# A depthwise strided convolution on TensorE: from two 128x64 tiles a strip to eight 64x32 tiles a pair of strips

## The chip, the cores and the metric
The kernel runs on all eight cores of one Trainium2 chip (trn2), one image of the batch on each. The metric is the device time in microseconds of the slowest core. The five engines of a core are named TensorE (PE in the rows), VectorE (DVE), ScalarE (ACT), GpSimd (POOL) and SyncE (SP), the last of which issues all DMAs.

## What is computed
Input x is [8, 512, 128, 128] in float32. Cut to what matters:

```python
x = conv(sx, w_down, stride 2, pad 1, groups=256)   # 2 channels in, 1 out, 3x3 taps: [8,256,64,64]
xx = x[0]                                           # image 0 alone, needed on every core
labels = kmeans(minmax_normalised(xx), K=8, 10 iterations)      # clusters of the 256 channels
v5 = mean of x over the channels of each cluster    # [b,8,64,64], clusters sorted by a variance
mu, var = gmm_fit(v5, 2 components, 10 EM iterations)           # per image
gate = sigmoid(mu ordered by var, dot w_conv)[cluster of the channel]
x1 = bilinear_up_x2(repeat(gate*x + x, 2 channels) * w_up) + sx
y = relu6(w_guide @ mean(x1)); y = w_fuse @ y
out = x1 + relu6((y - bn_mean) * inv_std * bn_gamma + bn_beta)
```

## The kernel before
Every core convolves two images: the reference image (image 0, `x_ref`), from which all derive the clusters, and its own (`x_own`). A step g is a strip: image g // 16, s = g // 2 % 8 (16 input rows, 8 output rows), t = g % 2 (which 128 of the 256 output channels). A strip's input is [128 partitions, 2 halves i, 17 rows, 128]; it sits in one of XBUF = 5 buffers `xin`. The 128 partitions of half i are 64 groups of two input channels, so half i gives 64 output channels.

**A tap on TensorE.** `conv_unit` (line 787) does one tap of one strip: for each half i one matmul with a 128x64 matrix (`taps`, two entries a column, built by `diagonals`, line 456) into PSUM partitions 64i to 64i+63. The two halves are different column tiles of the array. The moving operand takes every second column and row of `xin` (504 or 512 elements). A float32 matmul is two records in the trace.

**Shared taps.** Of the nine taps, 3 or 4 (`SHARE`, lines 48 to 50) are done on VectorE (`half_tap`, line 1141) on a product that ScalarE made (`multiply`, line 610); one or two more (`POOL_SHARE`) are products of ScalarE (`multiply_for_pool`, line 629) added by GpSimd (`add_taps`, line 556). The last unit of a shared strip is a matmul of that sum with the selection matrix (line 804). Four own strips have none shared.

**PSUM.** `conv_sum(g)` is bank 0 or 3 by g % 2. The first unit of strip g waits until strip g-2 was evacuated by `take_ref` (line 670) or `take_own` (line 694) on ScalarE, so one strip is evacuated while the next is computed.

**Order on TensorE.** `reference_image` (line 936) puts, behind each strip's units, two grams (`gram_product`, line 929: 128x256 and 128x128 products of transposed chunks) and two turns (`turn`, line 918: transposes of a chunk) of earlier strips. The first turn waits for all constants (`setup_in`, line 948). `k_means` (line 971) then alternates small products with VectorE's chain (12 rounds); behind eleven of them it puts KM_UNITS = 3 units of the own image (line 998), 3 ahead of the first round (KM_FIRST) and GRAM_UNITS = 1 twice in the tail of the reference image. VectorE does KM_TAPS = 2 half taps in each round (line 1293). Whatever is left of the own image follows (line 1000) with the cluster means (`cluster_means`, line 845: one 128x32 matmul a strip, in four column tiles), whose last one increments `wide_ps`. The mixture (ten EM iterations) starts there, and the outputs follow it.

**Order on SyncE.** Strips 0 to XBUF-1 are issued first, with 240 KB of constants behind strip 1 and the other four set-up transfers behind strip XBUF-1 (lines 485 to 492). Strip g then waits until strip g-XBUF was convolved (`conv_ps`), its last row copied for the strip below (`halo`, GpSimd, line 542), and, in the own image, its inputs summed by ScalarE (`sums_done`, `sum_inputs`, line 649). The residual (x again) and the output use one ring of 19 slots after that.

```python
 794  if g >= 2:
 796      pe.wait_ge(conv_done, g - 1)
 811      mm = pe.matmul(dst[:, :, 1:] if kx == 0 else dst, taps[:, 2 * t + i, tap, :],
                         tap_input(g, i, ky, kx), start=n == 0, stop=last)
```

Of the kernel before, what the change touches and what calls it, by code (L numbers as in the profile page):

```python
# [33 lines left out]
G = P // 2  # L34
# [5 lines left out]
ADDED_TAPS = ((1, 2), (2, 1), (2, 2), (0, 2), (0, 0))  # L40
PE_TAPS = ((0, 1), (1, 0), (2, 0), (0, 0))
# [6 lines left out]
REF_SHARE = (3, 4, 3, 4, 3, 4, 3, 3, 3, 3, 3, 3, 3, 4, 3, 4)  # L48
OWN_SHARE = (0, 4, 0, 4, 0, 4, 4, 0, 4, 4, 4, 3, 4, 3, 3, 4)
SHARE = REF_SHARE + OWN_SHARE  # L50
REF_POOL = (2, 0, 0, 0, 2, 1, 2, 1, 2, 2, 2, 1, 2, 1, 2, 1)
OWN_POOL = (0, 0, 0, 0, 0, 0, 0, 0, 0, 0, 1, 2, 1, 2, 2, 1)
POOL_SHARE = REF_POOL + OWN_POOL

PE_AHEAD = 1


TAIL = STEPS + 8
# [33 lines left out]
MO_ODDS, MO_NK, MO_X, MO_IN, MO_OUT = 0, 64, 72, 80, 88  # L92
# [7 lines left out]
XBUF = 5  # L100
XIN = 2 * (XR + 1) * W
SLOT = XR * W
SUMMED = 9
SLOTS = 2 * SUMMED + 1

# [3 lines left out]
def shape_constants():  # L109
# [24 lines left out]
    for k, ch in enumerate(np.round(np.linspace(0.0, TILES * P - 1.0, K)).astype(np.int64)):  # L134
        c[ch % P, C_SEED + K * (ch // P) + k] = 1
# [3 lines left out]
    c[np.arange(P), C_SEL + np.arange(P) // 2] = 1  # L139
# [17 lines left out]
def build(nc, x_ref, x_own, w_down, w_conv, w_up, w_guide, w_guide_x, w_fuse, bn, consts, out):  # L157
    with ExitStack() as ctx:
# [17 lines left out]
        acc = early(2 * 2 * CN).rearrange("p (a i n) -> p a i n", a=2, i=2)  # L176
        product = early(2 * 2 * 2 * CN).rearrange("p (a n i m) -> p a n i m", a=2, n=2, i=2)
# [124 lines left out]
        pool_tap_done = sem("pool_tap_done")  # L302
        pool_product_ready = sem("pool_product_ready")
# [56 lines left out]
        up_means = sem("up_means")  # L360
        squeeze_x_ps = sem("squeeze_x_ps")
# [26 lines left out]
        def two_shared_before(g):  # L388

            return max(q for q in range(g) if shared(q) and shared_before(q) == shared_before(g) - 2)  # L390
# [5 lines left out]
        def pool_taps_through(g):  # L396

            return 2 * sum(POOL_SHARE[:g + 1])

        def in_psum(g):  # L400

            return g < STEPS or g >= TAIL

        def act_product(g, i):

            if in_psum(g):
                return ps[:, PS_ACC[place(g)[0]] + i, :].rearrange("c (r w) -> c r w", w=WC)
            return pool_product(g, 0, i)

        def pool_product(g, n, i):  # L410

            return product[:, shared_before(g) % 2, n, i, :].rearrange("c (r w) -> c r w", w=WC)

        def dve_sum(g, i):
            return acc[:, shared_before(g) % 2, i, :].rearrange("c (r w) -> c r w", w=WC)
# [40 lines left out]
        def diagonals(eng, t):  # L456
            sel = cst[:, C_SEL:C_SEL + G]
            for n, (ky, kx) in enumerate(ALL_TAPS):
# [6 lines left out]
                if n == len(PE_TAPS) - 1 or n == len(ALL_TAPS) - 1:  # L465
                    eng.drain().then_inc(taps_ready[t], 1)
# [67 lines left out]
        def _(pool):  # L534
# [21 lines left out]
            def add_taps(g):  # L556

                for n in range(POOL_SHARE[g]):
                    last = n == POOL_SHARE[g] - 1
                    for i in range(2):  # L560

                        pool.wait_ge(pool_product_ready, pool_taps_through(g - 1) + 2 * (n if last else n + 1) + i + 1)
                        if n > 0:

                            pool.wait_ge(pool_tap_done, pool_taps_through(g - 1) + 2 * (n - 1) + i + 1)
                        if last:

                            pool.wait_ge(tap_done, taps_through(g) - 1 + i)
                        first = ADDED_TAPS[SHARE[g] + (0 if last else n + 1)][1] == 0
                        dst = (dve_sum(g, i) if last else pool_product(g, 0, i))[:, :, first:]  # L570
# [35 lines left out]
        def _(act):  # L606
# [22 lines left out]
            def multiply_for_pool(g):  # L629

                if not POOL_SHARE[g]:
                    return
# [932 lines left out]
```

## Time and profile before
| | |
|---|---|
| median of 3 runs | 489.36 us (487.49 to 490.11) |
| profiled execution, first to last instruction, slowest core (5) | 489.1 us (all cores 479.0 to 489.1) |
| TensorE / VectorE / ScalarE / GpSimd busy | 76% / 65% / 56% / 24% |
| DMA moved | 135.85 MB, mean 278 GB/s |
| taps on TensorE (line 811) | 528 records, 138.3 us |
| shared taps on VectorE (line 1162) | 164 instructions |
| sums of shared taps on GpSimd (line 572) | 60 instructions, 74.9 us |

The profile is of one execution on the slowest core. The profile gives no other time of that execution than its span, which is 0.3 us below the median of the runs, so sums are made against the span and 0.3 us is added. "slots" in the rows is the memory that also holds `xin`, taps and partial sums; "ps" is PSUM. A busy TensorE counts the time from a product's start to its modelled end, and products overlap. PEclk is the share of 2.4 GHz that TensorE was granted.

### The profile page before, as it was taken

The page shows a single profiled execution, that of the slowest core. Times are in us where ns is not written, and L with a number is a line of the kernel's source. Part 1 is how long each engine was busy: PE and PEld are TensorE (multiplying, and loading weights), DVE is VectorE, ACT ScalarE, POOL GpSimd, SP SyncE. Part 2 cuts the span into 40 slices and gives each one's busy share as a digit, 9 for nine tenths or more (in the row PEclk, how much of TensorE's full clock was granted, in tenths as well). Part 3 has the DMA queues.
Part 4 walks back from the last instruction along what each step waited for, and adds up shares of the span by engine and source line. Part 5 has one row for each costly group of instructions (what it writes and reads, how often), then busy time and mean ns, then how long its engine had stood idle before and what let it go on. Part 6 is the DMA issues. An engine that isn't in the chain of part 4 may idle for free.

```text
span 489.1 us, 6038 instructions; the slowest of 8 cores (479.0 to 489.1 us)
## 1 busy us (share of the span) xinstructions
PE 371.3 (76%) x1906; PEld 227.7 (47%) x1906; DVE 316.1 (65%) x846; ACT 273.1 (56%) x400; POOL 118.6 (24%) x119
## 2 busy tenths in 40 slices
PE   0767999989889999998989999999777777740000
PEld 0212544434534545332238888888666665630000
DVE  2667988878678888988755554346777777752000
ACT  4444688776448273477815666332777778851000
POOL 0403368666000000017860000000333333300000
PEclk9978999999989999999999999787999999995555
DMA  7999999999936372999729999301899999999995
GB/s 194 316 335 322 339 330 341 321 340 325 345 141 224 122 281 98 311 317 337 269 100 300 336 345 341 129 0 49 318 324 314 316 318 328 346 350 353 350 372 212
DMA packets 20543, 135.85 MB, mean 278 GB/s; under 512 B 2464, under 2 KB 3744, under 8 KB 5152
## 3 DMA queue, kind: packets, MB, share of 16 engines
q1 hardware_dynamic: 20512, 135.47, 81.6%
q8 instruction: 15, 0.25, 0.2%
q14 instruction: 16, 0.13, 0.1%
HBM read 101.91 MB, written 33.55 MB: 277 GB/s over the span
## 4 chain that ended last, share of the span: by engine, by line
PE 37%; DMA 30%; DVE 9%; ACT 7%; SPq 4%; issue 3%; ACTq 2%; POOL 0%; DVEq 0%; POOLq 0%
DMA out<-slots 15%; PE ps L811 10%; PE ps L860 8%; DMA slots<-x_own 6%; DMA bnp<-bn 5%; DMA slots<-x_ref 4%; PE ps L932 3%; PE ps L964 3%; SPq L492 2%; DVE ps L1162 2%; PE ps L891 2%; PE ps L1059 2%; PE ps L905 2%; DVE slots L1162 2%; PE ps L804 2%
## 5 line engine op out<-in xcount | busy, mean ns | idle before, releaser
L811 PE MATMUL ps<-slots 128*64 128x504 f32 (+1 forms) x528 | 138.3, 651 | 18.3 <-DMA slots<-x_ref 14.3
L1162 DVE SCALAR_TENSOR_TENSOR ps<-slots,wd,ps 128x512 f32<-128x512 f32 x116 | 78.7, 750 | 33.5 <-ACT ps L626 32.4
L1502 DVE SCALAR_TENSOR_TENSOR slots<-ps,scale,slots 128x1024 f32<-128x1024 f32 x62 | 76.8, 1279 | 25.1 <-PE ps L1059 18.9
L572 POOL TENSOR_TENSOR slots<-slots 128x504 f32<-128x504 f32 (+1 forms) x60 | 74.9, 1278 | 47.0 <-ACT slots L646 31.6
L1059 PE MATMUL ps<-interp,pairs 128*128 128x256 f32 x256 | 61.4, 393 | 25.0 <-DVE slots L1502 25.0
L811 PEld LDWEIGHTS ps<-slots 128*64 128x64 f32 x528 | 37.2, 141 | 89.7 <-issue 85.9
L748 ACT ACTIVATE slots<-slots,shift 128x2048 f32<-128x2048 f32 x31 | 62.1, 2003 | 16.5 <-DVE slots L1502 10.8
L1059 PEld LDWEIGHTS ps<-interp,pairs 128*128 128x128 f32 x256 | 48.9, 196 | 34.3 <-issue 27.9
L588 POOL TENSOR_TENSOR interp<-cst 128x1024 f32<-128x1024 f32 x16 | 30.0, 1897 | 141.9 <-PE ps L1059 141.7
L626 ACT ACTIVATE ps<-slots,wd 128x512 f32<-128x512 f32 x48 | 33.0, 718 | 34.6 <-DMA slots<-x_ref 27.0
L860 PE MATMUL ps<-conv,cst 128*128 128x256 f32 x168 | 45.9, 420 | 0.0
L646 ACT ACTIVATE slots<-slots,wd 128x504 f32<-128x504 f32 (+1 forms) x60 | 41.7, 761 | 4.5 <-DVE ps L1162 2.5
L551 POOL COPY slots<-slots 128x256 f32<-128x256 f32 x28 | 12.1, 432 | 114.3 <-PE ps L811 51.6
L860 PEld LDWEIGHTS ps<-conv,cst 128*128 128x128 f32 x168 | 33.1, 208 | 4.2
L667 ACT ACTIVATE slots<-slots 128x2048 f32<-128x2048 f32 x18 | 34.1, 1895 | 0.0
L1162 DVE SCALAR_TENSOR_TENSOR slots<-slots,wd,ps 128x512 f32<-128x512 f32 x48 | 33.6, 741 | 0.0
L804 PE MATMUL ps<-slots,cst 128*64 128x512 f32 x112 | 29.1, 596 | 2.8 <-POOL slots L572 1.5
L697 ACT ACTIVATE conv<-ps 128x512 f32<-128x512 f32 x16 | 9.6, 598 | 38.6 <-PE ps L811 25.3
L932 PEld LDWEIGHTS ps<-slots 128*128 128x128 f32 x128 | 20.5, 190 | 20.4 <-ACTq L692 17.1
L932 PE MATMUL ps<-slots 128*128 128x128 f32 (+1 forms) x128 | 25.2, 340 | 4.6 <-ACTq L692 4.5
L737 ACT ACTIVATE pairs<-ps 128x512 f32<-128x512 f32 x32 | 17.3, 594 | 19.1 <-PE ps L1050 19.1
L656 ACT ACTIVATE slots<-slots 128x2048 f32<-128x2048 f32 (+2 forms) x18 | 27.5, 1527 | 0.9
(208 smaller groups left out, 412.2 us busy)
## 6 DMA issues: line engine op xcount, KB each, us to landing
slots<-x_ref SPq DMA_DIRECT2D x16, 2048.0 KB, 19.1
slots<-x_own SPq DMA_DIRECT2D x16, 2048.0 KB, 12.3
slots<-x_own SPq DMA_DIRECT2D x27, 1024.0 KB, 19.4
out<-slots SPq DMA_DIRECT2D x27, 1024.0 KB, 22.3
slots<-x_own SPq DMA_DIRECT2D x4, 960.0 KB, 9.4
out<-slots SPq DMA_DIRECT2D x4, 960.0 KB, 4.7
late_slot<-x_own SPq DMA_DIRECT2D x1, 1024.0 KB, 5.0
out<-late_slot SPq DMA_DIRECT2D x1, 1024.0 KB, 24.6
```

What stands on the lines that cost most here:

```text
L572: pool.tensor_tensor(dst, of, dst, ALU.add).then_inc(pool_tap_done, 1)
L626: act.activation(act_product(g, i), tap_input(g, i, ky, kx), ACT.Copy, scale=wd[:, 2 * place(g)[2] + i, k:k + 1]).then_inc(product_ready, 1)
L646: act.activation(pool_product(g, n, i)[:, :, kx == 0:], tap_input(g, i, ky, kx), ACT.Copy, scale=wd[:, 2 * place(g)[2] + i, k:k + 1]).then ...
L667: act.activation(c, c, ACT.Copy, accum_out=xsum[:, t, i, s + 1:s + 2])
L748: act.activation(c, c, ACT.Identity, bias=shift[:, 2 * t + i:2 * t + i + 1])
L804: mm = pe.matmul(half(g, i), cst[:, C_SEL:C_SEL + G], dve_sum(g, i), start=False, stop=True)
L811: mm = pe.matmul(dst[:, :, 1:] if kx == 0 else dst, taps[:, 2 * t + i, tap, :], tap_input(g, i, ky, kx), start=n == 0, stop=last)
L860: pe.matmul(ps[:, bank, 2 * P:4 * P], ident, conv[:, 0, 0:2 * P], start=True, stop=True)
L932: m = pe.matmul(ps[:, PS_GRAM + a, a * P:TILES * P], xT[:, q % 2, a * P:(a + 1) * P], xT[:, q % 2, a * P:], start=q == 0, stop=q == CHUNKS ...
L1059: mm = pe.matmul(ps[:, PS_UP + m // 2, (m % 2) * 2 * W:(m % 2 + 1) * 2 * W], pairs[:, m, :], interp[:, 2 * m:2 * m + 2, :].rearrange("c r ...
L1162: dve.scalar_tensor_tensor(dst, tap_input(g, i, ky, kx), wd[:, 2 * t + i, k:k + 1], so_far, ALU.mult, ALU.add).then_inc(tap_done, 1)
L1502: m = dve.scalar_tensor_tensor(dst, up[:, at], scale[:, 2 * t + i:2 * t + i + 1], dst, ALU.mult, ALU.add)
```

## The change
Two strips (t = 0 and 1 of one s) are convolved as a pair. The 128 partitions of a half are cut into two row halves r of 64, the tap matrices are 64x32, and a tap of the pair is eight matmuls, one in each of the eight 64x32 tiles: strip, half i, row half r. The strip with t = 0 writes row half r of half i to quarter 2i + r of PSUM's partitions, the strip with t = 1 to quarter 2i + 1 - r, in its own bank. So the channels of t = 1 stand with neighbouring quarters swapped, which is put right in the seeds, in the copy `take_pairs`, and by `natural_order` in the mixture. No tap is shared any more, XBUF is 6, and both strips' `conv_ps` come at the pair's end; a pair's first unit waits for both evacuations of the pair before. A pair has nine units; GRAM_UNITS is 2, KM_FIRST and KM_UNITS stay 3, each now of a pair. The own image has 72 units of eight matmuls.

```diff
-G = P // 2
+ROWS = P // 2
+G = ROWS // 2
+PAIRS = S
-GRAM_UNITS, KM_FIRST, KM_UNITS = 1, 3, 3
-GRAM_TAPS, KM_TAPS = 4, 2
-SHARE = REF_SHARE + OWN_SHARE
-POOL_SHARE = REF_POOL + OWN_POOL
+PAIR_SHARE = (0,) * 2 * S
+SHARE = tuple(n for n in PAIR_SHARE for _ in range(TILES))
+GRAM_UNITS, KM_FIRST, KM_UNITS = 2, 3, 3
-XBUF = 5
+XBUF = 6
...
-            multiply(0)
-            multiply_for_pool(0)
-            multiply(1)
-            for g in range(STEPS):
...
-                take_ref(g)
...
+            for k in range(PAIRS + 1):
+                if k > 0:
+                    take_ref(2 * k - 2)
+                    take_ref(2 * k - 1)
...
+                if k > 0:
+                    for q in range(4 * k - 4, 4 * k):
+                        take_turn(q)
...
-            for g in range(STEPS, BOTH):
...
+            for g in range(STEPS, BOTH, 2):
                 sum_inputs(g)
+                multiply(g + 2)
+                sum_inputs(g + 1)
                 take_own(g)
+                take_own(g + 1)
+                multiply(g + 3)
...
+            def tile_out(g, i, r):
+
+                q = 2 * i + (r if place(g)[2] == 0 else 1 - r)
+                return conv_sum(g)[QUAD * q:QUAD * (q + 1)]
...
+            def conv_unit(k, n):
+
+                two = 2 * k, 2 * k + 1
+                last = n == units(k) - 1
                 if n == 0:
+                    for g in two:
+                        arrived(pe, g)
+                    bordered(pe, two[1])
+                    if k >= 1:
+
+                        pe.wait_ge(conv_done, 2 * k)
...
+                for t, g in enumerate(two):
+                    for i in range(2):
+                        for r in range(2):
+                            rows_ = slice(ROWS * r, ROWS * (r + 1))
...
+                            tap = pe_taps(g)[n]
+                            ky, kx = ALL_TAPS[tap]
+                            dst = tile_out(g, i, r).rearrange("c (r w) -> c r w", w=WC)
+                            mm = pe.matmul(dst[:, :, 1:] if kx == 0 else dst, taps[rows_, 2 * t + i, tap, :],
+                                           tap_input(g, i, ky, kx)[rows_], start=n == 0, stop=last)
+                    if last:
+                        mm.then_inc(conv_ps, 1)
...
             def reference_image():
+                for k in range(PAIRS):
+                    if k >= 2:
+                        gram_product(4 * k - 6)
+                        gram_product(4 * k - 5)
+                    conv_unit(k, 0)
+                    if k >= 1:
+                        if k == 1:
                             pe.wait_ge(setup_in, 16 * SETUP_DMAS)
+                        turn(4 * k - 4)
+                        turn(4 * k - 3)
+                    conv_unit(k, 1)
+                    conv_unit(k, 2)
+                    if k >= 1:
+                        gram_product(4 * k - 4)
+                        gram_product(4 * k - 3)
+                        turn(4 * k - 2)
+                        turn(4 * k - 1)
+                    for n in range(3, units(k)):
+                        conv_unit(k, n)
...
+            means_before = {
+                2 * PAIRS - 2: [(s, 0) for s in (0, 2, 4, 1, 3, 5)],
+                2 * PAIRS - 1: [(0, 1), (2, 1), (4, 1), (6, 0), (1, 1), (3, 1), (5, 1), (6, 1)],
             }
...
+            def natural_order():
+
+                pe.wait_ge(stored_means, 1)
+                for values, at, n in ((sorted_member[:, 1, :], MO_MEMBER, K), (cmean[:, 1:2], MO_MEAN, 1)):
+                    for q in range(P // QUAD):
+                        m = pe.matmul(ps[QUAD * q:QUAD * (q + 1), PS_MORE, at:at + n],
+                                      cst[:, C_ID + QUAD * (q ^ 1):C_ID + QUAD * ((q ^ 1) + 1)], values,
+                                      start=True, stop=True)
+                m.then_inc(natural_ps, 1)
...
                     squeeze_x(0)
+                    natural_order()
...
-                    own_conv(KM_TAPS)
```

## Rows read from the trace of the kernel before
**Rows 1.** Windows by stage: us, busy us of each engine, PEclk, DMA share, GB/s.
```profile
48.00:124.00 76.00, 72.89 (x360) 34.84 (x356) 61.94 (x84) 56.27 (x104) 48.95 (x49) 1.00 0.99 333
...
138.00:194.00 56.00, 52.33 (x297) 26.64 (x297) 47.75 (x242) 26.69 (x37) 2.67 (x5) 0.97 0.44 162
194.00:252.00 58.00, 53.81 (x243) 16.30 (x244) 46.58 (x86) 39.10 (x72) 25.01 (x26) 1.00 0.79 268
...
342.00:489.00 147.00, 67.91 (x353) 57.64 (x351) 74.89 (x61) 75.96 (x60) 26.27 (x14) 0.83 0.94 326
```
**Rows 2.** Chain that ended last, 226 to 253 us: start, us, what.
```profile
226.23 15.24 DMA slots<-x_own
...
251.71 1.02 PE ps L852 x2
```
**Rows 3.** Timeline of one k-means round: start, us, engine line op. Then 194.67.
```profile
163.96 1.06 PE L964 MATMUL ps<-member,slots 128*128 128x8 f32 x8
...
165.90 2.97 PE L811 MATMUL ps<-slots 128*64 128x512 f32 x12
...
168.02 0.17 DVE L1289 TENSOR_TENSOR member<-dist,kbest 128x16 f32<-128x16 f32 x1
...
168.80 0.39 PE L964 MATMUL ps<-member,slots 128*128 128x8 f32 x2
...
194.67 2.93 PE L811 MATMUL ps<-slots 128*64 128x504 f32 x12
```
**Rows 4.** TensorE's timeline, own image after k-means.
```profile
203.08 11.88 PE L811 MATMUL ps<-slots 128*64 128x512 f32 x52
...
232.75 1.92 PE L852 MATMUL ps<-conv,mean_w 128*32 128x512 f32 x12 [0.56 <-ACTq L698]
...
238.38 1.06 PE L852 MATMUL ps<-conv,mean_w 128*32 128x512 f32 x8
```
**Rows 5.** TensorE's timeline, start of the reference image.
```profile
19.64 1.12 PE L811 MATMUL ps<-slots 128*64 128x512 f32 x4 [1.63 <-DMA slots<-x_ref]
...
30.47 7.07 PE L811 MATMUL ps<-slots 128*64 128x512 f32 x20 [3.42 <-ACTq L685]
...
41.85 0.66 PE L925 MATMUL ps<-cst,slots 128*128 128x128 f32 x4 [3.45 <-DMA bnp<-bn]
...
48.60 1.57 PE L932 MATMUL ps<-slots 128*128 128x256 f32 x8
50.01 0.60 PE L925 MATMUL ps<-cst,slots 128*128 128x128 f32 x4
50.54 2.92 PE L811 MATMUL ps<-slots 128*64 128x512 f32 x12
53.39 1.57 PE L932 MATMUL ps<-slots 128*128 128x256 f32 x8
```
**Rows 6.** TensorE's timeline: end of the reference image, start of k-means.
```profile
122.88 1.08 PE L804 MATMUL ps<-slots,cst 128*64 128x512 f32 x4
...
138.01 1.06 PE L964 MATMUL ps<-member,slots 128*128 128x8 f32 x8 [0.53 <-DVEq L1240]
```
**Rows 7.** ScalarE's timeline: a strip's arrival, evacuations of L682 and L697, input sum.
```profile
48.46 1.39 ACT L626 ACTIVATE ps<-slots,wd 128x512 f32<-128x512 f32 x2 [2.31 <-DMA slots<-x_ref]
...
119.25 0.69 ACT L682 ACTIVATE slots<-ps,pivot 128x512 f32<-128x512 f32 x1 [1.82 <-PE ps L804]
119.84 0.19 ACT L682 ACTIVATION_READ_ACCUMULATOR slots<-ps,pivot 128x1 f32 x1
...
136.45 1.80 ACT L656 ACTIVATE slots<-slots 128x1920 f32<-128x1920 f32 x1
...
168.92 0.60 ACT L697 ACTIVATE conv<-ps 128x512 f32<-128x512 f32 x1 [9.56 <-PE ps L811]
```
**Rows 8.** Window 30.5 to 35.4 us, columns as in rows 1.
```profile
30.50:35.40 4.90, 4.90 (x12) 1.58 (x14) 2.44 (x5) 1.76 (x3) 0.40 (x1) 0.50 1.01 338
```
**Rows 9.** TensorE's timeline, eighth EM iteration: the squeeze products.
```profile
309.68 0.95 PE L1017 MATMUL ps<-chmean,late_slot 128*128 128x1 f32 x8
```

More of the change, by code:

```diff
@@ L386, in shared_before, with earlier_in_acc @@
             return sum(shared(q) for q in range(g))
-        def two_shared_before(g):
-            return max(q for q in range(g) if shared(q) and shared_before(q) == shared_before(g) - 2)
+        def earlier_in_acc(g):
+            return max(q for q in range(g) if shared(q) and shared_before(q) == shared_before(g) - ACCS)
         def taps_through(g):
             return 2 * sum(SHARE[:g + 1])
[L396 to L402, printed above, removed]
         def act_product(g, i):
[L406 to L412, printed above, removed]
+            return ps[:, PS_ACC[place(g)[0]] + i, :].rearrange("c (r w) -> c r w", w=WC)
         def dve_sum(g, i):
-            return acc[:, shared_before(g) % 2, i, :].rearrange("c (r w) -> c r w", w=WC)
+            return acc[:, shared_before(g) % ACCS, i, :].rearrange("c (r w) -> c r w", w=WC)
         def conv_strip(g):
@@ L554, in next_halo @@
                 pool.drain().then_inc(halo, 1)
[L556 to L570, printed above, removed]
-                        of = pool_product(g, 0 if last else n + 1, i)[:, :, first:]
-                        pool.tensor_tensor(dst, of, dst, ALU.add).then_inc(pool_tap_done, 1)
             for g in range(BOTH):
@@ L622, in multiply @@
                 for i in range(2):
[L623 removed]
+                    if g > 0:
                         act.wait_ge(tap_done, taps_through(g - 1) - 1 + i)
@@ L816, in units_in_order @@
-            def units_in_order(steps):
-                order_ = []
-                for g in steps:
-                    late = POOL_SHARE[g] > 0 and g + 1 in steps
-                    of = [(g, n) for n in range(units(g) - late)]
-                    if g - 1 in steps and POOL_SHARE[g - 1]:
-                        of.insert(PE_AHEAD, (g - 1, units(g - 1) - 1))
-                    order_.append(of)
-                return order_
-            own_units = iter([unit for of in units_in_order(range(STEPS, BOTH)) for unit in of])
+                    for g in two:
+                        arrived(pe, g)
@@ L840, in _ @@
-                (BOTH - 1, 0): [(s, 1) for s in range(0, S, 2)],
-                (BOTH - 1, units(BOTH - 1) - 1): last_strips[0],
+                2 * PAIRS - 2: [(s, 0) for s in (0, 2, 4, 1, 3, 5)],
+                2 * PAIRS - 1: [(0, 1), (2, 1), (4, 1), (6, 0), (1, 1), (3, 1), (5, 1), (6, 1)],
             }
-            strips_in_order = [strip for part in (*means_before.values(), last_strips[1]) for strip in part]
+            strips_in_order = [strip for part in (*means_before.values(), *last_strips) for strip in part]
@@ L1148, in half_tap @@
                     bordered(dve, g)
-                if i == 0 and h >= 2 and (last if in_psum(g) else n == 0):
-                    dve.wait_ge(conv_ps, two_shared_before(g) + 1)
+                if i == 0 and h >= ACCS and last:
+                    dve.wait_ge(conv_ps, earlier_in_acc(g) + 1)
                 if n == 0:
```

168 lines of the change are left out of this document (52 added, 116 removed).

## The prediction
> **What bounds the kernel now.** I read the stages first, then the order of TensorE's work inside each, then the chain of waits. The stage table [rows 1] splits the program. From 48 to 124 us, the reference image, DMA is 99% busy and TensorE 73 of 76 us: two limits almost level. From 138 to 194 us k-means runs with DMA at 0.44, so something else sets the pace. From 194 to 252 us the rest of the own image is convolved with DMA at 0.79. From 342 us on the results stream at 0.94 of DMA and 326 GB/s; nothing of the change lies there, and the mixture before it is a serial chain. So the end moves with the moment when the own image is done. The chain there [rows 2] runs through 15.24 us of waiting for input strips, then the last strips' shared taps, and ends with the means product at 251.71 + 1.02 = 252.73 us.
>
> In k-means the bound is TensorE's filler: the next member product starts at 168.80 right behind the convolution begun at 165.90, while VectorE began writing the members at 168.02 [rows 3].
>
> **Prices.** A float32 product is two records, two passes over its tile. The long stretch of 52 records [rows 4] is 26 passes of two 64-column tiles together: (11.88 - 0.61) / 25 = 0.451 us a pass, 0.61 being the length of one record in that row's group, of which all but 0.45 overlaps the next. A tap of one strip is thus 0.90 us. The means products read contiguous data in 32-column tiles: twelve records take 1.92 us [rows 4], three tiles at a time and four passes, (1.92 - 0.62) / 3 = 0.43; eight records take 1.06, four tiles at a time, two passes. So four column tiles cost no more than two, and the stride of the taps' input accounts for 0.02 a pass. A stretch of convolution costs 0.15 beyond its passes: 50.54 to 53.39 is 2.85 for six [rows 5]. Two grams with two turns cost 50.54 - 48.60 = 1.94, of which 1.41 is the grams.
>
> **Pass with eight tiles.** No row shows 64-row tiles, nor four strided streams from the same partitions. Below: the 0.43 of contiguous data. Above: row halves that take turns, 0.90. I take 0.45, as in the nearest row, because the tile count up to four did not move it. A unit of two strips is then 0.90 us, where two taps cost 1.80. The path holds 16 (rest of pair 1) + 108 (pairs 2 to 7) + 144 (own image) = 268 passes, so each 10 ns a pass is 2.7 us.
> The Trainium skill's TensorE: Matmul & The Clock Gate, section Part 3, gives a packed group the length of one product plus about 4 ns for each further tile. If six further tiles cost 24 ns in each of the 268 passes, the sum would be 6.4 us more, about 501; the step from two tiles to four in the rows above shows no such growth.
>
> **Reference image.** Before, twelve strips take 123.96 - 48.60 us, 12.56 a pair [rows 5, 6].
> 1. Setup. Turns need the constants, which SyncE queues behind the first XBUF strips. Now they land at 41.85, and strip 5 behind them at 48.46 [rows 5, 7]. With six buffers strip 5 goes ahead, the same bytes are in by about 48.2, and TensorE stands behind unit 0 of pair 1 until then, where before it had done the fourth strip by 48.60. Pair 0 (strips in at 19.64 [rows 5]) is done near 31 and is hidden. After 48.2 pair 1 needs 8 units 7.2, two stretches 0.3, turns and grams 0.53 + 1.94 = 2.5, and the clock. After 3.42 us idle at 30.47 the granted clock was 0.50 (1.2 GHz) to 35.4, and ten passes took 7.07, which at 0.45 are 4.7 [rows 5, 8]: 2.4 lost. Here the idle time is 12 us; I put 2.5. Pair 1 ends at 60.7.
> 2. Exchange. Both PSUM banks belong to the pair, so unit 0 of the next waits for both evacuations, which before ran under the other bank's strip. One is 0.69 then 0.19, 119.25 to 120.03, with its signals 0.9 [rows 7]; two and the pass's tail are 1.96, beside 1.5 of grams: 0.45 uncovered.
> 3. Pace. 9 units 8.1 + three stretches 0.45 + grams and turns 3.9 + 0.45 = 12.9 a pair. This is over DMA's 12.56, so transfers are hidden now and there is no catching up. 60.7 + 6 x 12.9 = 138.1 against 123.96: **+14.1**.
> 4. To k-means took 14.05 (123.96 to 138.01 [rows 6]). Two units more in the gram tail are 1.8, the wait for a turn there, partly covered now, gives back 1.1: **+0.7**.
> The removed products and sums of ScalarE, VectorE and GpSimd (VectorE 62 us busy in this stage [rows 1]) take nothing off here, TensorE being the longer.
>
> **K-means.** Eleven rounds keep their three units, 2.90 of 4.84 us [rows 3]; the two half taps on VectorE per round lay beside TensorE's products. From 138.01 to the last round the mean was 4.95; I put 4.84: **-1.2**. Forty units are done by then (4 + 3 + 33), so the pair ends after units 9, 18, 27 and 36 fall inside rounds, with a unit still to come and nothing to cover the two evacuations: 0.60 then the same read of 0.19, 0.75 with signals [rows 7], so 1.65 each time. In the first round ScalarE is still at the pair's four input sums, 1.80 and some 0.17 each [rows 7], until about 158.5 and the wait is 3.8: 3 x 1.65 + 3.8 = **+8.8**. Own convolution resumes at 194.67 [rows 3] + 22.4 = 217.1.
>
> **Rest of the own image.** 32 units 28.8, four stretches 0.6; exchanges 1.65, then 0.9 and 1.65 each with a 1.95 block of means, then evacuation, mean, mean 2.8: 40.4 us, done at 257.5. The last pair's load starts when the fifth own pair is done (222) and needs 12.6, so it is in by 236, before TensorE asks at 247: the 15.24 of input wait go. Before, this part took 252.73 - 194.67 = 58.1: **-17.6**. What is late next is TensorE itself. Sum so far 14.1 + 0.7 - 1.2 + 8.8 - 17.6 = **+4.8**.
>
> **Mixture.** The order of tile 1's channels is put right by 16 short records and two VectorE copies, the products right behind the squeeze products (eight in 0.95 [rows 9]) ahead of the sums. One at a time as in the member products (eight in 1.06 [rows 3]) 1.8; four tiles at once about 0.5; **+0.8**. The copy with swapped blocks is as long as before. Halo rows, the changed weights, the means' order and SyncE's queue cost nothing while loads are ahead; if they weren't, a strip is 6.3 us.
>
> Total +5.6 on a span of 489.1. The median of the runs, 489.4, is 0.3 above that span: **495.0 us**. Passes between 0.435 and 0.475 and 2 us of sloppiness in the waits give 489 to 503.
>
> **Rivals.**
> A. Reading contention. Four strided streams per partition lengthen the pass to 0.48 to 0.56: +8 to +29, 503 to 524. For: the stride alone costs 0.02 with two. Against: four contiguous streams cost nothing.
> B. The row halves take turns, so the change does not do what it says: 0.90 a pass, + 268 x 0.45 = 121, 615 us. Each strip's bank is written by both row halves, in different quarters of 32 partitions. For it speaks only that no row shows it. The Trainium skill's TensorEngine Tiling (Array Packing), section Restrictions and Gotchas, says that different row tiles cannot access the same PSUM bank simultaneously; held to the letter, that is this case.
> C. Faster: the exchanges are covered. They are 2.7 + 8.8 + 5.1 = 16.6 us of my sum. If ScalarE's evacuations end within TensorE's other work, the kernel comes to 478; it beats the old one once 8 us of the 16.6 vanish. For: ScalarE is far from busy, with its multiplications gone. Against: unit 0 waits for the count of both strips, and TensorE takes its work in order.
> D. No change: passes at 0.428, the row for contiguous data, - 268 x 0.022 = 5.9: 489.
>
> **Numbers.** Two programs under 0.5% apart (2.4 us, 487 to 492) can't be told apart. Forecast 58%, of which 4 lie within 0.5%; A 12%; B 8%; C 10%; D 12%. Faster 0.10, same 0.16, slower 0.74. The range 485 to 515 leaves out B, the top of A and most of C, some 19%.
>
> **What would show it.** Eight tap records starting together every 0.45 us, or every 0.9 (B), or between (A). Constants landing near 48 and TensorE idle before. Pair ends 12.9 apart and the reference image done at 138. In k-means four rounds longer than the rest. No wait for a strip after k-means, means done near 257. An end of the reference image near 124, or the means before 250, would prove me wrong.

## The result and the profile after

The changed kernel takes 508.46 us at the median of four runs (507.73 to 510.13), the kernel before 488.43 (486.48 to 490.11) beside it: ratio 1.0417, 95% interval 1.0376 to 1.0459, slower. The forecast was +5.6 us; +20 were measured. The direction held, and so did most terms; one, the exchanges inside k-means, carries 12 of the 14 us that are missing. In some executions several cores show a lower granted clock and take longer; the ratios and intervals below leave those out, the medians do not.

I read the totals first. The page of the changed kernel, parts 1 and 2:

```profile
span 508.4 us, 8832 instructions; the slowest of 8 cores (502.6 to 508.4 us)
...
PE 368.7 (73%) x3586; PEld 228.8 (45%) x3586; DVE 185.3 (36%) x652; ACT 194.4 (38%) x284; POOL 43.8 (9%) x59
...
PEclk9985999999996779879999899998899999985555
```

VectorE fell from 65% to 36% busy, ScalarE from 56% to 38%, GpSimd from 24% to 9%: the removed shared taps were real work, but taking it away did not bring the end forward. The line to stop at is PEclk: 6, 7, 7, 9, 8 and 7 stand in its middle, where k-means is. The windows by stage, core 0, in the columns of [rows 1]:

```profile
47.00:139.00 92.00, 88.46 (x1151) 39.76 (x1150) 14.09 (x12) 20.10 (x52) 4.62 (x12) 0.98 0.95 305
154.30:228.60 74.30, 62.86 (x684) 29.16 (x684) 32.95 (x218) 33.12 (x52) 3.25 (x8) 0.80 0.65 204
228.60:271.80 43.20, 37.55 (x567) 14.30 (x559) 3.73 (x22) 5.50 (x16) 1.64 (x7) 0.99 0.45 160
```

K-means has a granted clock of 0.80 over 74 us; before it was 0.97 in a window of 56 us [rows 1], and that was one fall in the first round, behind which the clock stayed at 1.00. The kernel before, core 5, first 17 us of k-means:

```profile
138.00:155.00 17.00, 15.81 (x85) 7.85 (x85) 13.99 (x72) 8.54 (x14) 0.88 (x2) 0.90 0.37 143
```

To see where the time went I took the same milestones from the traces of all kernels. Each number is the median of the eight cores: the first turn on TensorE, the first member product (k-means starts), the time to the last member product (rounds) and how much of it passed at half clock, from there to the end of the last means product, and the moment that ends; then the mixture, from there to the end of ScalarE's first shift for the outputs.

| us | first turn | k-means starts | rounds | at half clock | rest of own image | means done | mixture |
|---|---|---|---|---|---|---|---|
| before | 40.3 | 135.3 | 54.8 | 3.4 | 60.4 | 250.9 | 83.9 |
| after | 46.6 | 154.1 | 71.8 | 23.6 | 43.2 | 270.1 | 89.1 |
| a1 constants early | 35.8 | 142.6 | 73.3 | 26.9 | 43.2 | 258.9 | 85.2 |
| a2 two bank sets | 46.6 | 150.4 | 55.3 | 3.4 | 41.2 | 247.3 | 85.9 |
| a3 filler products | 46.5 | 154.3 | 63.9 | 3.4 | 43.1 | 261.8 | 85.0 |
| a4 both (second time) | 36.1 | 139.0 | 55.3 | 3.4 | 41.9 | 236.1 | 86.7 |
| a5 no reordering | 48.4 | 155.9 | 73.3 | 26.7 | 44.1 | 272.9 | 85.4 |
| a6 two sets, image 0 only | 48.1 | 151.7 | 71.9 | 22.2 | 43.1 | 267.6 | 88.2 |
| a7 sums behind evacuations | 48.0 | 155.9 | 72.3 | 27.3 | 43.1 | 271.4 | 85.0 |
| a9 KM_FIRST 5 | 46.1 | 156.2 | 60.1 | 6.8 | 41.3 | 257.6 | 85.2 |
| b1 before, constants early | 38.7 | 135.1 | 54.8 | 3.4 | 60.7 | 250.2 | 84.6 |
| b2 before, no shared taps | 39.8 | 187.5 | 54.9 | 3.4 | 105.3 | 347.6 | 84.1 |

a5, a6 and a7 ran on a chip where the first turn of these kernels came about 1.5 us later. On the two slowest cores (5 before, 0 after) the sum is +16.3 to k-means, +19.6 in its rounds, -16.8 in the rest of the own image, -3.0 in the mixture and +3.1 behind it: +19.2, for two spans 19.3 apart. The mixture's length scatters between cores of one execution (83.1 to 89.6 before, 84.9 to 91.5 after), so the last two are no effect to explain.

**Start.** TensorE's timeline, core 0, first 50 us:

```profile
18.54 11.00 PE L755 MATMUL ps<-slots 64*32 64x512 f32 x144 [18.54 <-DMA slots<-x_ref]
33.63 1.22 PE L755 MATMUL ps<-slots 64*32 64x512 f32 x16 [4.08 <-ACTq L622]
46.30 1.11 PE L855 MATMUL ps<-cst,slots 128*128 128x128 f32 x4 [11.45 <-DMA bnp<-bn]
```

Pair 0 is nine units, 144 records, in one piece. Then one unit of pair 1, and 11.45 us of idle time that the constants end. Of these the kernel before had 3.45 [rows 5]; 4.45 come from the constants landing at 46.30 and not at 41.85, and 3.55 from TensorE reaching the wait at 34.85 and not at 38.40.

**Pace.** One pair of the reference image, same view:

```profile
58.75 1.57 PE L862 MATMUL ps<-slots 128*128 128x256 f32 x8
60.83 1.13 PE L755 MATMUL ps<-slots 64*32 64x512 f32 x16 [0.51 <-ACTq L622]
61.90 0.66 PE L855 MATMUL ps<-cst,slots 128*128 128x128 f32 x4
62.48 2.06 PE L755 MATMUL ps<-slots 64*32 64x504 f32 x32
64.47 1.57 PE L862 MATMUL ps<-slots 128*128 128x256 f32 x8
65.88 0.60 PE L855 MATMUL ps<-cst,slots 128*128 128x128 f32 x4
66.41 5.68 PE L755 MATMUL ps<-slots 64*32 64x504 f32 x96
72.02 1.57 PE L862 MATMUL ps<-slots 128*128 128x256 f32 x8
```

Ninety-six records are twelve passes of eight tiles: (5.68 - 0.63) / 11 = 0.459 us from pass to pass, 0.63 being the length of one record here. The single records show it directly: eight start at 66.410 to 66.457, the next eight at 66.886 to 66.949, the next at 67.338 to 67.402. From 58.75 to 72.02 a pair takes 13.27 us; over the pairs of this stage the mean is 13.37. The unit at 60.83 stands 0.67 us behind the two grams (58.75 + 1.41), where the evacuations of both strips (L622) are awaited.

**An exchange in k-means.** The same view around the fifth round:

```profile
178.87 2.07 PE L755 MATMUL ps<-slots 64*32 64x512 f32 x32
182.61 1.13 PE L755 MATMUL ps<-slots 64*32 64x512 f32 x16 [1.68 <-ACTq L635]
183.68 1.06 PE L897 MATMUL ps<-member,slots 128*128 128x8 f32 x8
...
185.07 1.03 PE L897 MATMUL ps<-kt,ones 128*128 128x8 f32 x4 [0.29 <-DVE kt L1198]
186.03 5.29 PE L755 MATMUL ps<-slots 64*32 64x504 f32 x48
191.25 1.18 PE L897 MATMUL ps<-member,slots 128*128 128x8 f32 x8
```

Two units end a pair, TensorE stands 1.68 us for the evacuations, and the third unit belongs to the next pair. That much was forecast. What follows was not: the next three units take 5.29 us instead of 2.9 to 3.0. Windows of the same core give the reason; the granted clock is the number behind the busy times:

```profile
157.40:171.10 13.70, 10.52 (x95) 4.31 (x87) 4.67 (x29) 12.47 (x16) 0.80 (x2) 0.50 0.78 261
171.10:184.70 13.60, 11.34 (x158) 5.82 (x142) 5.88 (x39) 3.46 (x7) 0.83 (x2) 1.00 0.28 92
184.70:191.50 6.80, 6.51 (x57) 2.29 (x54) 2.74 (x19) 5.93 (x6) 0.00 (x0) 0.50 0.99 266
```

At 184.7 the clock drops to 0.50, 1.2 GHz, and stays there to 191.5. Just before it TensorE had waited those 1.68 us, beside some 0.3 us in each round for VectorE. The round from 183.68 to 191.25 takes 7.57 us instead of 4.85, with no wait of its own for a bank: the price of the exchange is paid a second time, in the round behind it. The Trainium skill's TensorE: Matmul & The Clock Gate, section "HAM oscillation — how this bites in real kernels", describes a loss of this kind for a kernel whose bursts are shorter than its waits for DMA: each burst begins at the low rate again. The trace here agrees in kind only: its waits, 1.68 us, are shorter than the bursts between them and end with ScalarE.

The same wait does not always cost the clock. Core 1 of this execution, the third exchange (the fourth, at 217.69, waited 1.68 us) and the window that holds both:

```profile
201.22 1.13 PE L755 MATMUL ps<-slots 64*32 64x512 f32 x16 [1.69 <-ACTq L635]
```

```profile
190.90:229.00 38.10, 32.71 (x450) 16.65 (x457) 20.48 (x135) 8.38 (x20) 1.64 (x4) 1.00 0.76 249
```

Cores 5 and 6 did the same. So the rounds run from 69.1 us with 17.1 at half clock (cores 1, 5) to 74.3 with 30.2 (cores 0, 7) in one execution, and what decides it for a single exchange was not settled.

**Rest of the own image.** TensorE's timeline:

```profile
237.24 8.47 PE L755 MATMUL ps<-slots 64*32 64x512 f32 x144 [1.70 <-ACTq L635]
246.53 1.92 PE L782 MATMUL ps<-conv,mean_w 128*32 128x512 f32 x12 [0.82 <-ACTq L635]
248.38 8.44 PE L755 MATMUL ps<-slots 64*32 64x512 f32 x144
258.75 1.92 PE L782 MATMUL ps<-conv,mean_w 128*32 128x512 f32 x16 [1.93 <-ACTq L635]
...
269.93 1.88 PE L782 MATMUL ps<-conv,mean_w 128*32 128x512 f32 x4 [0.91 <-ACTq L635]
```

A whole pair is 8.4 us without a gap, no strip is waited for, and every idle time is an evacuation (L635).

### The profile page after: what moved, and what is told of

Its sections match the earlier page's. It is cut to its first block, busy times and chain, and to the rows that moved or that the text cites. A ratio compares the mean times of both kernels' runs of the same rounds, so it can differ in the third digit from the quotient of the medians.

```text
span 508.4 us, 8832 instructions; the slowest of 8 cores (502.6 to 508.4 us)
## 1 busy us (share of the span) xinstructions
PE 368.7 (73%) x3586; PEld 228.8 (45%) x3586; DVE 185.3 (36%) x652; ACT 194.4 (38%) x284; POOL 43.8 (9%) x59
## 4 chain that ended last, share of the span: by engine, by line
PE 52%; DMA 22%; ACT 6%; SPq 4%; DVE 2%; issue 2%; ACTq 1%; DVEq 0%
PE ps L755 27%; DMA out<-slots 15%; PE ps L790 8%; DMA bnp<-bn 5%; PE ps L897 4%; PE ps L862 3%; DMA slots<-x_own 3%; SPq L467 2%; ACT slots L619 2%; PE ps L835 2%; PE ps L855 2%; PE ps L821 2%; ACT conv L634 2%; PE ps L1003 1%; ACT slots L593 1%
## 5 line engine op out<-in xcount | busy, mean ns | idle before, releaser
L755 PE MATMUL ps<-slots 64*32 64x512 f32 (+1 forms) x2304 | 155.0, 667 | 35.8 <-DMA slots<-x_ref 18.5
L755 PEld LDWEIGHTS ps<-slots 64*32 64x32 f32 x2304 | 43.9, 112 | 113.5 <-issue 113.1
L1446 DVE SCALAR_TENSOR_TENSOR slots<-ps,scale,slots 128x1024 f32<-128x1024 f32 x62 | 77.0, 1280 | 27.3 <-PE ps L1003 18.9
L686 ACT ACTIVATE slots<-slots,shift 128x2048 f32<-128x2048 f32 x31 | 62.1, 2002 | 19.1 <-DVE slots L1446 13.3
L1117 DVE TENSOR_REDUCE lo_part<-slots 128x2 f32<-128x1024 f32 x8 | 9.8, 1221 | 117.6 <-ACTq L621 117.6
L628 ACT ACTIVATE slots<-ps 128x256 f32<-128x256 f32 x32 | 12.3, 384 | 53.5 <-PE ps L855 51.1
L619 ACT ACTIVATE slots<-ps,pivot 128x512 f32<-128x512 f32 x16 | 11.0, 687 | 36.6 <-PE ps L755 34.4
L855 PE MATMUL ps<-cst,slots 128*128 128x128 f32 x64 | 10.5, 289 | 12.2 <-DMA bnp<-bn 11.5
L897 PEld LDWEIGHTS ps<-member,slots 128*128 128x128 f32 x96 | 12.8, 207 | 12.9 <-issue 9.5
L994 PE MATMUL ps<-cst,conv 128*128 128x128 f32 x126 | 16.4, 273 | 0.0
## 6 DMA issues: line engine op xcount, KB each, us to landing
slots<-x_ref SPq DMA_DIRECT2D x16, 2048.0 KB, 16.5
slots<-x_own SPq DMA_DIRECT2D x27, 1024.0 KB, 19.6
out<-slots SPq DMA_DIRECT2D x27, 1024.0 KB, 22.2
```

The costliest lines, as they stand in the source:

```text
L619: act.activation(xp[:, s % 2, t, :], conv_sum(g), ACT.Identity, bias=pivot[:, t:t + 1], accum_out=xp_part[:, t, s:s + 1])
L686: act.activation(c, c, ACT.Identity, bias=shift[:, 2 * t + i:2 * t + i + 1])
L755: mm = pe.matmul(dst[:, :, 1:] if kx == 0 else dst, taps[rows_, 2 * t + i, tap, :], tap_input(g, i, ky, kx)[rows_], start=n == 0, stop=last)
L855: m = pe.transpose(ps[:, PS_T + h, t * P:(t + 1) * P], xp[:, s % 2, t, (q % 4) * P:(q % 4 + 1) * P], ident)
L897: m = pe.matmul(ps[:, bank, col:col + K], weights(t), values[:, t, :], start=t == 0, stop=t == TILES - 1)
L1446: m = dve.scalar_tensor_tensor(dst, up[:, at], scale[:, 2 * t + i:2 * t + i + 1], dst, ALU.mult, ALU.add)
```

## The experiments

Two theories of the missing 14 us. **Theory 1**: a pair owns both PSUM banks, so every exchange of pairs leaves TensorE idle; in k-means the idle time also costs granted clock. **Theory 2**: the eight-tile products or their surroundings are dearer than priced (reading contention, DMA, ScalarE's sums). Late constants are a separate, additive term.

**a1_setup_early.** The constants go out behind strip 1 instead of behind strip 5.

```diff
-            sp.dma_start(cst[:, C_SIGNED:], consts[:, C_SIGNED:]).then_inc(setup_in, 16)
-            for tile, src in ((wc[:, :], w_conv), (wu[:, :, :], w_up), (bnp[:, :, :], bn)):
-                sp.dma_start(tile, src).then_inc(setup_in, 16)
...
+                    (the same, in the loop of the first strips, behind strip 1)
```

> The changed kernel with all set-up constants issued behind strip 1 and not behind strip 5. Theory 1 (the wait for the constants holds TensorE behind unit 0 of pair 1 and nothing later catches up): the first turn comes near 34 us where it came at 46.3, the pace of 13.3 us a pair stays, the reference image ends 12 us earlier, the whole takes 495 to 498 us. Rival (DMA sets the pace of the reference image, the wait is made good by it): pairs 2 to 4 wait for strips and the whole gains under 4 us.

Measured: 497.32 us (495.23 to 498.64), 1.018 [1.0119, 1.0241] of the kernel before. The first turn comes at 35.8, k-means starts 11.5 us earlier, and the rounds are no shorter (73.3 beside 71.8). TensorE's timeline, where rows of the changed kernel had 46.30:

```profile
35.72 1.11 PE L855 MATMUL ps<-cst,slots 128*128 128x128 f32 x4
```

**b1_before_setup_early.** The same edit in the kernel before.

> The kernel before with its constants issued behind strip 1. The wait of 3.45 us at 41.85 goes. Theory 1: the reference image ends up to 3 us earlier, as DMA's pace of 12.56 us a pair stands next to TensorE's, and the whole gains 1 to 4 us, against 12 in the changed kernel: the extra wait belongs to the sixth buffer. Rival: no difference, as DMA binds there.

Measured: 489.75 us, 1.0009 [0.9966, 1.0052]; first turn 38.7 instead of 40.3, k-means at 135.1 instead of 135.3. No gain; the rival stands. Late constants cost 11.5 us in the changed kernel and nothing here, where DMA is at 1.00 of its share from 48 to 124 us: that transfers set the pace and make up for the wait is argued from this share. The sixth buffer and the faster pairs were not taken apart, as no run has one without the other.

**a2_two_bank_pairs.** Pairs alternate between two sets of two banks, free at that time; a pair waits for the pair before the last, and one pair for a bank that k-means used (`km_cov`).

```diff
-            return ps[:, PS_CONV[g % 2], :]
+            pair = g // 2
+            two = PS_CONV if pair % 2 == 0 else (6, 7) if pair < PAIRS else (5, 6)
+            return ps[:, two[g % 2], :]
...
-                    if k >= 1:
+                    if k >= 2:
...
-                        pe.wait_ge(conv_done, 2 * k)
+                        pe.wait_ge(conv_done, 2 * k - 2)
+                    if k == PAIRS + 1:
+                        pe.wait_ge(km_cov, 1)
```

> The changed kernel with pairs alternating between two sets of PSUM banks, so that a pair's first unit waits for the evacuation of the pair before the last. Theory 1 (exchange with nothing beside it, and the clock that falls in it): no gap of 0.5 to 0.7 us between the pairs of the reference image (4 us in all), k-means rounds from 70 down to 54 to 56 us, the granted clock 1.00 after the first rounds, the rest of the own image 4 us shorter; the whole 482 to 487 us. Rival 2 (the units of 64x32 tiles themselves lengthen the rounds, or lower the clock): k-means still takes over 64 us and clocks of 0.5 remain in it; the whole about 500.

Measured: 486.54 us at the median, 0.9967 [0.9928, 1.0007]. Means done 22.8 us earlier than in the changed kernel: 3.7 ahead of k-means, 16.5 in its rounds, 2.0 behind where 4 were expected (medians need not add up). Half clock is back at 3.4 us. TensorE's timeline, three member products and the units between:

```profile
155.75 1.06 PE L901 MATMUL ps<-member,slots 128*128 128x8 f32 x8
...
157.85 2.96 PE L759 MATMUL ps<-slots 64*32 64x504 f32 x48
160.74 1.06 PE L901 MATMUL ps<-member,slots 128*128 128x8 f32 x8
...
165.59 1.06 PE L901 MATMUL ps<-member,slots 128*128 128x8 f32 x8
```

Rounds of 4.85 to 5.0 us, as before the change, with the same eight-tile products. That ends theory 2 for k-means.

**a3_fill.** Idle time and clock taken apart: banks and waits stay as changed, and TensorE does four constant products of no use ahead of each of the four waits in k-means.

```diff
+                    if PAIRS < k <= PAIRS + 4:
+                        for _ in range(4):
+                            pe.matmul(ps[:, PS_GRAM + 1, 0:2 * P], ident, cst[:, 0:2 * P], start=True, stop=True)
                         pe.wait_ge(conv_done, 2 * k)
```

> The changed kernel with four 128x256 products of constants (1.7 us) on TensorE ahead of the wait for the evacuations at the four pair changes of k-means. It keeps the exchange and takes only the idle time out. Theory 1: the clock stays at 1.00 behind those four changes, k-means falls from 70 to about 62 us, the whole to about 501. Rival 2 (the clock falls for the small tiles, not for the idle time): k-means stays at 70 or grows by the 2 us of products.

Measured: 504.61 us (499.08 to 508.93), 1.0306 [1.0223, 1.0388]; rounds 63.9, half clock 3.4 us. TensorE's timeline of the same exchange as above:

```profile
174.48 2.06 PE L758 MATMUL ps<-slots 64*32 64x512 f32 x32
176.46 1.99 PE L737 MATMUL ps<-cst 128*128 128x256 f32 x8
178.39 1.13 PE L758 MATMUL ps<-slots 64*32 64x512 f32 x16
179.45 1.06 PE L900 MATMUL ps<-member,slots 128*128 128x8 f32 x8
...
184.27 1.06 PE L900 MATMUL ps<-member,slots 128*128 128x8 f32 x8
```

The exchange still costs its two microseconds, but the round behind it is 4.82 us. So of the 16.5 us that the exchanges cost in k-means, 63.9 - 55.3 = 8.6 are the exchanges themselves and 71.8 - 63.9 = 7.9 the clock. From the start of the two units to the unit behind the exchange it is 3.91 us here and 3.74 in the changed kernel, so the products do not shorten the exchange, and the gain is the clock's. For the rounds, useless work in the wait is faster than the wait. The whole was expected at about 501 us and missed that; its interval still touches that of the changed kernel (1.0388 and 1.0376).

**a4_both.** a1 and a2 together.

> The changed kernel with both repairs: constants behind strip 1 and pairs alternating between two sets of PSUM banks. Theory 1 (the two losses are separate and add): means done near 236 us where the two-bank version had 247, the whole 475 to 479 us. Rival (with TensorE earlier, DMA sets the pace of the reference image): pairs wait for strips, means done at 241 to 245, the whole 481 to 484 us.

Measured: 486.61 us at the median, ratio 0.9759 [0.9669, 0.9849] on a chip where the kernel before takes 495.92. The interval lies below 1. The expected 475 to 479 us cannot be read off a chip on which the kernel before is slower too; means are done at 238.0, nearer to theory 1 than to the rival. **a4_again**, the same kernel on another chip:

> The changed kernel with both remedies (constants behind strip 1, two sets of PSUM banks for the pairs), once more, as what the next run is read against. Theory 1: first product at 36 us, k-means from 140, its rounds 55, means done 238, whole 476 to 480 us at the median of undisturbed runs, 10 to 14 below the kernel before. Rival (the gain at the means is lost again behind them, to the clock in the EM iterations): 483 us or more.

Measured: 481.75 us against 487.82, 0.9843 [0.9788, 0.9897]: 7.7 us by the ratio, short of the expected 10 to 14. Means are done at 236.1, 14.8 us ahead of the kernel before; half of that is lost behind them, for a reason that no run settles. TensorE's timeline, two first units of pairs, with no idle time ahead of them:

```profile
48.26 1.14 PE L759 MATMUL ps<-slots 64*32 64x512 f32 x16
...
60.95 1.14 PE L759 MATMUL ps<-slots 64*32 64x512 f32 x16
```

A pair now takes 12.69 us, and TensorE and the transfers are both busy throughout this stage: the two limits are level again. Window of core 6, in the columns of [rows 1]:

```profile
48.00:134.00 86.00, 85.36 (x1105) 42.47 (x1104) 18.89 (x30) 21.17 (x56) 5.06 (x13) 1.00 1.00 334
```

**a6_two_banks_ref.** Two sets of banks in the reference image alone.

> The changed kernel with two sets of banks in the reference image alone; the own image keeps the exchange. Theory 1: k-means begins 4 us earlier and its rounds stay at 69 to 74 us with 17 to 30 us at half clock, the whole 504 to 505 us: the exchange costs little where grams lie beside it. Rival (the exchanges cost the same everywhere): the whole 495 to 499 us.

Measured: 509.19 us, 1.0299 [1.0223, 1.0376] on the chip where the kernel before takes 495.92. K-means starts 4.2 us earlier than in a5 and a7 there, its rounds are unchanged. So the seven exchanges up to the first own pair cost 4 us in all, 0.6 each, and those of k-means 16.5.

**a7_sums_second.** ScalarE's four input sums of the first own pair (2 us each) go behind its evacuations.

```diff
-                sum_inputs(g)
-                multiply(g + 2)
-                sum_inputs(g + 1)
+                if g > STEPS:
+                    sum_inputs(g)
+                    sum_inputs(g + 1)
                 take_own(g)
                 take_own(g + 1)
-                multiply(g + 3)
+                if g == STEPS:
+                    sum_inputs(g)
+                    sum_inputs(g + 1)
```

> The changed kernel with ScalarE's four input sums of the first own pair behind its two evacuations and not ahead of them. Theory 1: the first exchange in k-means waits 1.7 us and not 2.8, so the rounds shorten by 1 us, or by up to 4 where the clock is no longer lost there; the whole 504 to 508 us. Rival (the long first wait starts the falls of the clock in k-means): the time at half clock falls from 24 to under 8 us and the rounds to 64 us, the whole 499 to 501 us.

Measured: 510.79 us; rounds 72.3 beside 73.3 in a5 on the same chip, half clock 27.3 us. The longer first wait is worth 1 us and does not start the low clock: on core 0 of the changed kernel the clock fell at 157.4, during the two units ahead of that wait. It fell in the first round in a2 and before as well, for 3.4 us. In the changed kernel it stays low longer or falls again behind the exchanges, and by a2 and a3 it does not where the idle time is gone.

**a5_no_reorder.** The reordering of the channels is left out, products and copies, so that the channels of every second strip stand in the wrong place from there on.

> The changed kernel without the products and copies that put tile 1's channels in order (left out: the reordering of tile 1's members and means, so its gates are those of neighbouring quarters). Theory 1: the eighth iteration of the mixture takes 7.5 us as in the kernel before where it took 7.9, on cores whose clock stays at 1.00. Rival (the reordering is dear, or lowers the clock): over 1 us less.

Measured: 511.57 us in one run. TensorE's timeline of the changed kernel, then of a5, from one squeeze of the eighth EM iteration on:

```profile
325.57 1.97 PE L790 MATMUL ps<-conv,cst 128*128 128x256 f32 x8
...
330.45 0.95 PE L961 MATMUL ps<-chmean,late_slot 128*128 128x1 f32 x8
331.33 0.25 PE L945 MATMUL ps<-sorted_member,cst 128*32 128x8 f32 x8
331.41 0.22 PE L945 MATMUL ps<-cmean,cst 128*32 128x1 f32 x8
...
333.45 1.97 PE L790 MATMUL ps<-conv,cst 128*128 128x256 f32 x8
```

```profile
326.27 1.97 PE L790 MATMUL ps<-conv,cst 128*128 128x256 f32 x8
...
331.14 0.95 PE L961 MATMUL ps<-chmean,late_slot 128*128 128x1 f32 x8
...
333.82 1.97 PE L790 MATMUL ps<-conv,cst 128*128 128x256 f32 x8
```

7.88 against 7.55 us: the reordering costs 0.33. Its sixteen records take 0.24, all four column tiles at once.

**a9_km_first_5.** Only where the exchanges stand: `KM_FIRST = 5` in place of 3 moves them to the end of a round's units.

> The changed kernel with KM_FIRST = 5 in place of 3: five convolution units stand ahead of the first k-means round, three in each of the others, so that the four pair changes inside the k-means fall at or just behind the end of a round and not in its middle. Nothing else changes. Theory 1 (an exchange costs what it does because it stands ahead of the round's member products and leaves TensorE idle, about 2.1 us each, and the idle stretches lower the granted clock): the evacuations lie beside the sums of the round, for which TensorE waits anyway. From first to last member product 55 to 60 us (71.8 in the changed kernel), below 10 us of it at the low clock (23.6), the k-means starts 1.8 us later by the two moved units, the rest of the own image is 1.8 us shorter or the same, and the whole is 488 to 495 us. Rival (the price of an exchange does not depend on where it stands): rounds 64 us or more, half clock over 15 us, whole 503 us or more.

Measured: rounds 60.1, half clock 6.8 us, k-means 2.1 us later, the rest 1.9 us shorter, means done at 257.6: 12.5 us earlier for one number. The exchanges behind the first one lie where TensorE waited for VectorE anyway. The whole missed its expectation: 504.25 us (497.7 to 504.69), 1.0312 [1.0243, 1.038]. The median core ended at 491.0, but the slowest core is the metric. Windows of the profiled execution, core 6 (502.5 us), then core 0 (491.4 us):

```profile
275.00:290.00 15.00, 15.00 (x49) 12.99 (x49) 5.16 (x31) 6.57 (x10) 0.00 (x0) 0.50 0.99 342
```

```profile
275.00:290.00 15.00, 14.72 (x96) 13.21 (x94) 8.70 (x58) 10.12 (x14) 0.00 (x0) 1.00 0.97 342
```

Both had finished the means within 1 us of each other. Core 6 then stayed at half clock for the first EM iterations and did 49 products where core 0 did 96. It lost some more between 320 and 335 us, at 0.78. In three of the four runs one core took 502 to 503 us, with a mean clock of 0.89 against about 0.92 on most others. What decides which core loses the clock there was not settled.

**a8_both_clock.** An attempt at that, on top of a4: four more filler products in the first EM iteration and three in the last.

> The kernel of the run before this with more filler products in the first and the last EM iteration (WARM_START third entry 3 to 7, WARM_LAST first entry 4 to 7). Theory 1 (cores lose the clock at the turn into the mixture stage and at its end, and the slowest core is one that lost it): from means done to the first shift 82 to 84 us on every core, where the others have 84 to 91, and the whole 3 to 6 us below that run. Rival (the fillers are too late or too few, or they cost what they save): within 1 us of it, and the first iteration longer by the fillers.

Measured: 476.55 us at the median, 0.9809 [0.976, 0.9859]; that is 5.2 us below a4_again, in the range of theory 1, but the two intervals overlap. Its mechanism does not show: in the profiled executions the mixture takes 87.3 us beside 86.7, 85.8 to 92.3 by core beside 83.5 to 91.5, where 82 to 84 were expected on every core. Whether the fillers gain anything stays open.

**b2_before_no_share.** What the eight tiles are worth: the kernel before with no shared taps, so all nine on TensorE with two tiles.

```diff
-REF_SHARE = (3, 4, 3, 4, 3, 4, 3, 3, 3, 3, 3, 3, 3, 4, 3, 4)
+REF_SHARE = (0,) * 16
...
(OWN_SHARE, REF_POOL and OWN_POOL likewise; multiply is skipped)
```

> The kernel before with all shares of VectorE and GpSimd set to zero: all nine taps of every strip on TensorE as in the changed kernel, but with two tiles of the array (one strip at a time). Both theories: the reference strip costs 36 passes of two tiles, 36 x 2 x 0.22 us or about 20 us for what the changed kernel does in 12.9 to 13.4 for a pair, that is 40 against 13.4 us for two strips if a tile pair holds TensorE for 0.45 us each, or 20 if the two halves of a bank overlap. The kernel before spent 88.0 us on the reference image with 14 shared strips; I expect the k-means to start at 180 to 195 us, the rest of the own image to take 90 to 110 us, the whole 550 to 590 us. If the whole were below 520 us, the eight tiles would not be what pays for the move of the taps, and the cost of the change would have to be looked for in the layout.

Measured: 585.89 us in one run, means done at 347.6. TensorE's timeline:

```profile
60.95 8.34 PE L811 MATMUL ps<-slots 128*64 128x512 f32 x36
...
71.17 8.34 PE L811 MATMUL ps<-slots 128*64 128x512 f32 x36
```

A strip's 36 records are 18 passes of two tiles: (8.34 - 0.61) / 17 = 0.455 us a pass. The same pass with eight tiles is 0.459. (The expectation took the 36 records for 36 passes.) Two strips take 20.4 us here and 13.37 in the changed kernel. So moving all taps to TensorE costs 96.7 us at the means, and the pairs in eight tiles give back 77.5 with their exchanges and late constants, 100.3 with two sets of banks (a2).

## Why the prediction was wrong

1. **Pass with eight tiles, 0.45.** Right: 0.459, and b2's two tiles are at 0.455. Rivals A (0.48 to 0.56), B (0.90) and D (0.428) fall. The Trainium skill's TensorEngine Tiling (Array Packing), Restrictions and Gotchas, bars different row tiles from one PSUM bank at the same time. By it the pass would be 0.90; the trace does not agree, and the measurement decides: both row halves write one bank, in different quarters of its partitions, and the records of a pass start within 0.07 us of each other. The Trainium skill's 4 ns a tile (TensorE: Matmul & The Clock Gate, Part 3) does not show from pass to pass either: 0.459 with eight tiles beside 0.455 and 0.451 [rows 4] with two is 4 to 8 ns for all six further tiles together, where an estimate by that figure is 24. The 0.428 of rival D is not in its row, which gives 0.433.
2. **Setup.** The mechanism was right and the size 1.9 us too long: forecast 48.2 for the constants and 60.7 for the end of pair 1, measured 46.3 and 58.8. a1 confirmed the cause, 11.5 us at the start of k-means.
3. **Exchange and pace.** 12.9 forecast, 13.37 measured, + 2.8 over six pairs. By the rows of the pair at 58.75 (13.27 us): with passes at 0.45 each stretch costs 0.19 more than them instead of 0.15 (+0.12), and the exchange leaves 0.67 uncovered instead of 0.45 (+0.22); the next one has 0.1 more. The end of the reference image, forecast at 138.1, came at 139.0, and k-means at 154.3 on core 0 against 152.8: the 1.9 gained at the setup hid most of it.
4. **K-means, "3 x 1.65 + 3.8 = +8.8".** This is the step that failed. As idle time it was right: 1.68 us for an exchange, 2.90 for the first where 3.8 was forecast, and by a3 less a2, 8.6 us for all. But I priced a wait as its own length. The waits cost as much again through the granted clock: 23.6 us of the rounds at 1.2 GHz instead of 3.4. The rounds without exchange (55.3 in a2) also did not gain the 1.2 us that I took off. Forecast +7.6, measured +17.0 by medians of the cores. I had priced half clock once, behind the setup wait, by [rows 5, 8], and did not ask it of the other waits that the change adds. The sign in [rows 1] was faint: 0.97 in k-means, which was one fall in its first round.
5. **Rest of the own image.** Right: -17.6 forecast, -17.2 measured by medians, -16.8 on the slowest cores. The 15.24 us of input wait [rows 2] went.
6. **Reorder.** 0.8 forecast, 0.33 measured.

To the means: +16.3 + 19.6 - 16.8 = +19.1 on the slowest cores, against +4.8 forecast. 12.0 of the 14.3 missing are step 4; 1.5 are steps 2 and 3 together, 0.8 step 5. Rival C, covered exchanges, was true as a mechanism though not of this kernel: a2 made it so and gained 22.8 us at the means where C had 16.6, the difference being mostly the clock. That 8 us less would be enough to beat the kernel before did not hold, as the sum it stood on was too low: 22.8 us less make a2 level with it (0.9967), and only with the constants early as well is it 1.6 to 2.4% faster.

The measured 508.5 us lie outside the 489 to 503 of the forecast's own mechanism. They lie within 503 to 524, the times of rival A, and within 485 to 515, but that is luck: the passes, by which A would come there, are at 0.459, and the waits and the clock that did it were in neither.

## What to carry to other kernels

When a change makes two strips share what they took turns at (here the two PSUM banks), count each place where the accumulator changes hands and ask what stands between the last product and the first of the next; two sets of banks cost a few lines and were worth 22.8 us. A TensorE wait of 1.7 us among short products is not safely priced by its length: here four exchanges cost 8.6 us as waits and 7.9 more through the granted clock, and some cores lost it behind all four, others behind two. Give the clock a term and a range of its own. And when a buffer is added, see what is queued behind the buffers: constants behind six strips rather than two cost 11.5 us in the new kernel, and behind five rather than two nothing in the old one.

## What the runs showed of the hardware that was not expected

- A TensorE that waited 1.68 us once in a round of short products was granted 0.50 from 184.7 to 191.5 us, while on core 1 waits of 1.69 and 1.68 us left the clock at 1.00; four useless products in place of the wait kept it at 1.00, and the round at 4.82 us instead of 7.57.
- Sixty-four-row tiles of one 128-partition operand, in pairs on one PSUM bank, run eight at a time at the pace of two: 0.459 and 0.455 us a pass.
- Cores that run the same instructions, 1 us apart, can end 11 us apart, with the difference in the mixture and the granted clock beside it (a9: 49 products at 0.50 and 96 at 1.00 in the same 15 us). With eight cores the slowest decides, so a gain that every core shows at the means (12.5 us in a9) can be nearly absent from the time of the kernel.
